# Short rows of dummy products in TensorE's waits: a decoder layer on one core

## The edit

Four entries named `warm` are put into TensorE's list: 12 products before the turn of x1 of batch 0 (`turn x1T 0`), 8 before the turn of the linear attention's output of batch 1 (`turn aoT 1`), 8 before its output projection (`attended 1`), and 8 before the first scores of pass 1 (`maxima 1 0`). Each product is of two 128 x 128 bf16 identities into a bank for gathered values that holds no open sum; bank 7 is taken before bank 6, and where the bank has been used, TensorE waits until its values have been read. The four places use bank 7 before its first values, so there is no such wait. No other engine's list is changed; no stage changes its place among the others.

```diff
 PE_ORDER = """
-kv 1 2, keys 0 0, turn x1T 0, keys 0 1, query 0, ...
-... qturn2 0 1, context 1 0,
-qturn2 0 2, turn aoT 1, qturn2 0 3, attended 1, probs 0 0 0, keys 1 0, values 0 0 0, qturn 1 0, qturn 1 1, qturn 1 2,
-qturn 1 3, maxima 1 0, kturn 1 0, ...
+kv 1 2, keys 0 0, warm 12, turn x1T 0, keys 0 1, query 0, ...
+... qturn2 0 1, context 1 0,
+qturn2 0 2, warm 8, turn aoT 1, qturn2 0 3, warm 8, attended 1, probs 0 0 0, keys 1 0, values 0 0 0,
+qturn 1 0, qturn 1 1, qturn 1 2, qturn 1 3, warm 8, maxima 1 0, kturn 1 0, ...
...
-            def keep_warm(steps):
+            def keep_warm(steps, into=6):
 
                 for _ in range(steps):
-                    pe.matmul(banks[6][:, 0:P], m["identb"][:, :], m["identb"][:, :], start=True, stop=True)
+                    pe.matmul(banks[into][:, 0:P], m["identb"][:, :], m["identb"][:, :], start=True, stop=True)
...
+                open_values, taken = [0, 0], [0, 0]
+
                 def values(j, g, k):
 
+                    open_values[g] = K - 1 - k
+                    taken[g] = 2 * j + g + 1
...
+                def warm(steps):
+
+                    free = [g for g in (1, 0) if open_values[g] == 0]
+                    if free:
+                        g = free[0]
+                        if taken[g]:
+
+                            pe.wait_ge(s["pv_emptied"], taken[g])
+                        keep_warm(steps, 6 + g)
```

More of the change, by code:

```diff
@@ L101 @@
 PE_ORDER = """
-kv 1 2, keys 0 0, turn x1T 0, keys 0 1, query 0, kturn 0 0, kv 1 3, kturn 0 1, qturn 0 0, qturn 0 1, qturn 0 2,
-maxima 0 0, qturn 0 3, maxima 0 1, maxima 0 2, q 1, sum 1, maxima 0 3, qturn2 0 0, linear 1, qturn2 0 1, context 1 0,
-qturn2 0 2, turn aoT 1, qturn2 0 3, attended 1, probs 0 0 0, keys 1 0, values 0 0 0, qturn 1 0, qturn 1 1, qturn 1 2,
-qturn 1 3, maxima 1 0, kturn 1 0, probs 0 0 1, maxima 1 1, probs 0 1 0, turn x1T 1, values 0 0 1, maxima 1 2,
-qturn2 1 0, keys 1 1, qturn2 1 1, probs 0 1 1, values 0 1 0, maxima 1 3, query 1, norm 0 0, kturn 1 1, qturn2 1 2,
@@ L107 @@
[L107 to L111, removed]
@@ L112 @@
-qturn2 3 3, norm 2 0, probs 3 0 0, values 2 1 1, probs 3 0 1, values 3 0 0, norm 2 1, turn x2T 0, probs 3 1 0,
-values 3 0 1, route 0, experts 1, probs 3 1 1, values 3 1 0, experts 2, values 3 1 1, norm 3 0, norm 3 1, experts 3,
-turn oxT 1, experts 2, project 1, experts 4, experts 5, turn x2T 1, experts 1, route 1, experts 4"""
+kv 1 2, keys 0 0, warm 12, turn x1T 0, keys 0 1, query 0, kturn 0 0, kv 1 3, kturn 0 1, qturn 0 0, qturn 0 1,
+qturn 0 2, maxima 0 0, qturn 0 3, maxima 0 1, maxima 0 2, q 1, sum 1, maxima 0 3, qturn2 0 0, linear 1, qturn2 0 1,
@@ new lines @@
+context 1 0, qturn2 0 2, warm 8, turn aoT 1, qturn2 0 3, warm 8, attended 1, probs 0 0 0, keys 1 0, values 0 0 0,
+qturn 1 0, qturn 1 1, qturn 1 2, qturn 1 3, warm 8, maxima 1 0, kturn 1 0, probs 0 0 1, maxima 1 1, probs 0 1 0,
+turn x1T 1, values 0 0 1, maxima 1 2, qturn2 1 0, keys 1 1, qturn2 1 1, probs 0 1 1, values 0 1 0, maxima 1 3,
+query 1, norm 0 0, kturn 1 1, qturn2 1 2, qturn2 1 3, values 0 1 1, qturn 2 0, qturn 2 1, qturn 2 2, maxima 2 0,
+probs 1 0 0, norm 0 1, probs 1 0 1, values 1 0 0, maxima 2 1, qturn2 2 0, qturn 2 3, probs 1 1 0, maxima 2 2,
@@ new lines @@
+values 1 0 1, qturn2 2 1, probs 1 1 1, values 1 1 0, maxima 2 3, qturn2 2 2, qturn 3 0, qturn 3 1, values 1 1 1,
+qturn2 2 3, qturn 3 2, norm 1 0, probs 2 0 0, maxima 3 0, probs 2 0 1, norm 1 1, qturn 3 3, qturn2 3 0, maxima 3 1,
+values 2 0 0, turn oxT 0, probs 2 1 0, values 2 0 1, maxima 3 2, values 2 1 0, probs 2 1 1, qturn2 3 1, maxima 3 3,
+qturn2 3 2, project 0, qturn2 3 3, norm 2 0, probs 3 0 0, values 2 1 1, probs 3 0 1, values 3 0 0, norm 2 1,
+turn x2T 0, probs 3 1 0, values 3 0 1, route 0, experts 1, probs 3 1 1, values 3 1 0, experts 2, values 3 1 1,
@@ L115 @@
+norm 3 0, norm 3 1, experts 3, turn oxT 1, experts 2, project 1, experts 4, experts 5, turn x2T 1, experts 1,
+route 1, experts 4"""
 ACT_ORDER = """
@@ L1548, in _ @@
             for stage, *at in FIRST:
-                if stage == "kv":
+                if stage == "warm":
+                    keep_warm(*at)
+                elif stage == "kv":
                     linear_kv(*at)
@@ L1781, in rest @@
                         norm(*at)
+                    elif stage == "warm":
+                        warm(*at)
                     elif stage == "project":
```

## What the kernel has to compute

```python
def linear_attention(x):                       # 16 heads of 16
    q, k, v = split_heads(layer_norm(x, gamma, beta) @ Wqkv)
    q, k = elu(q) + 1, elu(k) + 1
    out = (q @ (k.T @ v)) / (q @ k.sum(rows) + 1e-6)
    return x + merge(out) @ Wout
def cross_attention(x, ctx, mask):             # 16 heads of 16, 1024 keys
    s = (heads(x @ Wq + bq) @ heads(ctx @ Wk + bk).T) * 0.25
    return merge(softmax(where(mask, -inf, s)) @ heads(ctx @ Wv + bv)) @ Wp + bp
def experts(x):                                # top 2 of 8, widths 4 x 256, 4 x 512
    comb = normalised_top2(sigmoid(x @ router_w.T))
    return sum_e comb[:, e] * (relu(x @ W1[e]) ** 2 @ W2[e])
x = layernorm(x + linear_attention(x))
x = layernorm(x + cross_attention(x, ctx, mask))
x = layernorm(x + experts(x))
```

## Where the time went without the edit

| | before |
|---|---|
| time, median of 3 runs | 316.58 us (315.26 to 317.94) |
| the profiled execution, its own time | 317.82 us |
| its span | 316.1 us |
| mean granted TensorE clock | 0.95 |
| TensorE products, busy | 285.5 us (90%), 1895 |
| VectorE, busy | 238.3 us (75%) |
| ScalarE, busy | 151.5 us (48%) |
| chain that ended last | PE 66%, DVE 22%, issue 5%, ACT 3% |

### Profiler output for the unedited kernel

How to read it: one execution, slowest core, us unless ns; L and a number is a source line. 1 busy time by engine, 2 the same in 40 slices (tenths; PEclk the granted TensorE clock), 3 DMA queues, 4 the chain that set the end, 5 groups by cost and what they waited for, 6 DMA issues and landing times.

```text
span 316.1 us, 5455 instructions
## 1 busy us (share of the span) xinstructions
PE 285.5 (90%) x1895; PEld 231.5 (73%) x1895; DVE 238.3 (75%) x605; ACT 151.5 (48%) x279; POOL 83.0 (26%) x111
## 2 busy tenths in 40 slices
PE   4898888988899899999999999999999999999880
PEld 4777776777575654655679888889898998999670
DVE  6979755885897587889379899776677576576976
ACT  3486316132574496886853444334444444444330
POOL 4034153000596890400000000553524422000000
PEclk9999979595958999999999999999999999999997
DMA  6961400000023021200000000211121000000022
GB/s 182 310 169 8 136 0 0 2 0 0 3 74 95 0 84 51 68 1 1 2 0 2 0 3 0 66 55 48 35 68 34 2 0 4 0 0 2 1 69 73
DMA packets 18867, 13.02 MB, mean 41 GB/s; under 512 B 3856, under 2 KB 18704, under 8 KB 18704
## 3 DMA queue, kind: packets, MB, share of 16 engines
q1 hardware_dynamic: 18832, 12.60, 13.6%
HBM read 11.54 MB, written 1.05 MB: 40 GB/s over the span
## 4 chain that ended last, share of the span: by engine, by line
PE 66%; DVE 22%; issue 5%; ACT 3%; POOL 2%; DMA 1%; SPq 0%; DVEq 0%; ACTq 0%; POOLq 0%
PE bank L1447 29%; PE bank L1731 20%; PE bank L1628 4%; PE bank L1671 4%; DVE mx L1265 4%; PE bank L1646 3%; PE bank L1466 3%; PE bank L1583 2%; DVE st L1020 2%; DVE xr L1368 2%; DVE xr L1051 2%; DVE mterm L1351 1%; PE bank L1700 1%; DMA xr<-in_x 1%; DVE xtL L1061 1%
## 5 line engine op out<-in xcount | busy, mean ns | idle before, releaser
L953 ACT ACTIVATE xtf<-bank 128x512 f32<-128x512 f32 x48 | 28.8, 600 | 77.7 <-PE bank L1447 77.6
L1351 DVE TENSOR_TENSOR mterm<-xtf 128x512 f32<-128x512 f32 x48 | 35.8, 745 | 35.2 <-ACT xtf L953 35.0
L1265 DVE TENSOR_REDUCE mx<-bank 128x2 f32<-128x512 f32 x64 | 39.8, 686 | 11.7 <-PE bank L1628 11.6
L1731 PE MATMUL bank<-weH,qt 128*128 128x256 f32 x192 | 38.7, 284 | 1.0 <-DVE qt L1356 0.7
L1356 DVE TENSOR_TENSOR qt<-mterm,qt 128x512 fp32r<-128x512 f32 x48 | 34.6, 720 | 1.7
L1731 PEld LDWEIGHTS bank<-weH,qt 128*128 128x128 f32 x192 | 31.4, 190 | 3.3 <-DVE qt L1356 1.8
L961 ACT ACTIVATE qt<-xtf 128x512 fp32r<-128x512 f32 x48 | 30.5, 635 | 1.5
L716 POOL CAST weH<-raw 128x512 fp32r<-128x512 f32 x12 | 9.3, 771 | 82.1 <-PE bank L1731 82.1
L1731 PE MATMUL bank<-weL,qt 128*128 128x256 f32 x96 | 27.1, 282 | 0.0
L1368 DVE SCALAR_TENSOR_TENSOR xr<-bank,comb,xr 128x256 f32<-128x256 f32 x64 | 26.6, 476 | 0.5 <-PE bank L1731 0.4
L933 ACT ACTIVATE pr<-bank 128x512 f32<-128x512 f32 x32 | 16.6, 615 | 7.2 <-PE bank L1646 7.1
(11 more groups left out here) (231 smaller groups left out, 701.4 us busy)
## 6 DMA issues: line engine op xcount, KB each, us to landing
raw<-in_L_ffn_w SPq DMA_DIRECT2D x48, 128.0 KB, 2.2
xr<-in_x SPq DMA_DIRECT2D x8, 128.0 KB, 3.2
mterm<-in_mask_Bx1xSxS_bk SPq DMA_DIRECT2D x1, 1024.0 KB, 7.8
out<-xr SPq DMA_DIRECT2D x4, 256.0 KB, 2.2
raw<-in_L_attn_Wqkv SPq DMA_DIRECT2D x3, 256.0 KB, 3.8
cx<-in_ctx SPq DMA_DIRECT2D x2, 256.0 KB, 8.3
raw<-in_L_attn_Wout SPq DMA_DIRECT2D x1, 256.0 KB, 8.0
raw<-in_L_xattn_Wk SPq DMA_DIRECT2D x2, 128.0 KB, 5.4
```

Source lines behind the costliest of these rows:

```text
L953: act.activation(HID[:, n % 2, :], bank("h", n)[:, :], ACT.Relu).then_inc(s["act_emptied"], 1)
L1265: dve.tensor_reduce(m["mx"][:, i, first:first + 3:2, 0], bank("smax", j, i, n)[:, :].rearrange("p (h k) -> p h k", h=2), AX.X, ALU.max).th ...
L1351: chain(dve.tensor_tensor(HLOW[:, n % 2, :], HID[:, n % 2, :], HID[:, n % 2, :], ALU.mult))
L1731: ins = pe.matmul(y, {"H": HHI, "L": HLO}[x_][:, n % 2, i * P:(i + 1) * P], expert_weights(y_, u)[:, D:2 * D], start=(k == 0 and p == 0 an ...
```

## A guess before measuring

Between 36 and 105 us it took TensorE and short VectorE chains as alternate bounds, with half clock after longer waits; 0.7 + 1.3 + 2.0 = 4.0 us, nearly all on the path, gave 312.8 us, range 308.0 to 317.0 us.

## Timing with the edit

Faster: a run takes 0.52% less time than it did.

| | before | after |
|---|---|---|
| time, median of 17 runs each | 316.58 us (315.26 to 318.23) | 314.80 us (313.25 to 318.75) |
| ratio | 1 | 0.9948 (95% interval 0.9930 to 0.9966) |
| the profiled execution, its own time | 317.82 us | 314.95 us |
| its span | 316.1 us | 313.2 us |
| mean granted clock in it | 0.950 | 0.960 |

What follows compares the result with a forecast made beforehand.

Steps and rivals of the forecast that it cites:

- the output projection of batch 1: Projection after a 1.17 us wait: full clock saves about 2.7 of 5.47 us; at chance 0.5, counted as 1.3 us.
- That the dummies cost nothing: All 36 dummy products, 0.060 us each, fit into the waits they stand in; direct cost about 0.
- the row before the scores of pass 1: Stretch from 88 to 96 us, TensorE busy throughout: full clock saves about 4 us; at chance 0.5, counted as 2.0 us.
- the row before the turn of x1 of batch 0 (x1T 0): Stretch after the 2.00 us wait: full clock saves about 1.5 us; at chance 0.45, counted as 0.7 us.
- the half clock during the maxima of pass 0: Half clock at 56 to 62 us: has no dummies and stays; its stretch may move; no size given.
- nearly all on the path: The 4.0 us gain shortens the kernel almost fully, as scores and values of pass 1 follow one another on TensorE.
- the way to a slower kernel: Short rows don't keep the clock, shifted waits make one new fall: 319.0 us; slower by over 1% had chance 0.05.

Runs made afterwards that it cites:

- a fifth row: The changed kernel plus 16 dummy products in the 1.18 us wait before the first query turn of pass 2: 314.35 us, ratio 0.9912.

## Review

### Why the prediction was right or wrong

The prediction said 312.8 us, faster by 3.8 us; it was 314.8 us, faster by about 1.7 us. The direction was right and the size twice too large. Of the three places priced (the turn of x1 of batch 0, the projection, the scores), the dummies bought time at one.

**The main cause of the measured gain** is the clock of the output projection of batch 1. With two rows of 8 dummies in the waits ahead of it, TensorE was granted 2.4 GHz there in all four traces of kernels that had both rows, and 1.2 GHz for a part or all of it in the four traces of kernels that had not; the time from the projection's start to the next scores fell from 12.20 us to 9.80 us, 2.4 us. A kernel with these two rows alone took 314.52 us beside 316.64 us (ratio 0.9939, 0.9914 to 0.9964), which is the whole of the change's gain (0.9948, 0.9930 to 0.9966). The prediction's size for it when it works, 2.7 us, was near the 2.4 us measured; its chance of 0.5 looks low beside four traces of four. So this term, counted at 1.3 us, brought about 2 us, and by luck hid a part of what the other two missed. One row right before the projection, without the one before the turn of the attention's output, took 315.56 us, about half of the gain (ratio 0.9965, 0.9931 to 0.9999); in its trace the clock had fallen before the row came.

**That the dummies cost nothing** was right: before the projection there were 0.46 us of dummies and 0.70 us of remaining wait where 1.17 us of wait had been, and from the projection to the scores it took 9.80 us with the row before the scores and 9.84 us without.

**The step that failed first: the row before the scores of pass 1**, counted at 2.0 us, half of the sum. It was worth nothing that can be measured: the granted clock was still 0.50 from 84 to 88 us in the changed kernel, and the change without this row took 314.31 us beside the change's 314.80 us. The error that the traces show is in the size. The prediction took the busy TensorE of that stretch for the bound and halved 8 us to 4 us. In the one trace where the clock held there, from the scores to the norm took 16.58 us, against 18.50 us before: 1.9 us, not 4. At full clock VectorE, which takes the maxima, was busy 3.93 of 4 us from 84 to 88 us and TensorE 3.53 us, and the chain of waits ran over VectorE: it had become the bound. The sign stood in the kernel before, where VectorE was busy 3.93 of 4 us from 88 to 92 us at half clock too. Whether the chance of 0.5 was wrong is open: of the two traced executions with this row, both with the projection's rows as well, the clock held in one and fell in the other. And 0.8 us of the 1.9 us came without it: with the projection's rows alone the fall there was shorter, and the stretch took 17.67 us.

**The second: the row before the turn of x1 of batch 0 (x1T 0)**, counted at 0.7 us. In its own stretch it seems to work: in four traces with the row that stretch took 11.15 to 11.18 us, in three of four without it 12.1 to 12.4 us (in the fourth 11.17 us). But the kernel with this row alone took 316.85 us, no less than the 316.64 us of before, and beside the projection's two rows it added nothing either: 314.31 us with it, 314.52 us without. In all four traces with the row the half clock during the maxima of pass 0 came earlier, which the prediction had said might move, and in three it also lasted longer, which it had not priced: the stretch that holds it took 21.4 us in place of 20.8 us.

**The third: "nearly all on the path".** The work was on the path, and the traced execution of the changed kernel was 5.5 us ahead at the norm of pass 0, at 99 us (0.4 us of it stood before x1T 0 and need not be the change's). But a new fall came at the second half of pass 1 and the start of pass 2, where the kernel before has none in either of two traces: 0.76 over the window from 104 to 118 us in place of 1.00, which cost 2.6 us there. It stood in five of the six traces of kernels with some of the rows, at 1.2 to 2.6 us. The prediction had such a fall only as the way to a slower kernel, at a small chance, and did not take it off the likeliest case. A row of 16 more dummies in the wait of 1.18 us ahead of it did not cure it: 314.35 us, and a clock of 0.88 over that window. Its way to a slower kernel also doesn't add up as written: 36 dummies at 0.1 us and 2 us more make 322.2 us and not 319.0 us, if none lies in a wait; nothing else rests on it.

Why work that is shifted by some us, and is otherwise the same, loses its clock there was not settled. That the time goes with the clock is seen in 105 runs of all the kernels: the straight line through time against mean granted clock has a slope of -1.8 us for each 0.01 of clock, with a correlation of -0.93; the median clock went from 0.955 (41 runs of the kernel before) to 0.963 (the changed one), which by this line is 1.4 us of the 1.7 us. The Trainium skill, in "TensorE: Matmul & The Clock Gate", Part 1, says that the monitor behind the clock runs free of the kernel's start, so that equal kernels see it switch at different places. The traces agree as far as they go: with the same work up to there and no row, the clock after x1T 0 was 1.00 in one execution and 0.63 to 0.75 in three. By that rule whether a fall comes would be in part a matter of chance in each execution, and would give clusters of run times such as the kernel before has, 314.9 to 318.5 us. That is argued; no run tests it.

### What to carry to other kernels

Products that nobody reads cost nothing here in a wait of TensorE and can buy the clock of the dense work behind it; they pay where that work is long, dense and on the path, as the projection with 24 products, and where no other engine is as busy, as VectorE was at the scores. With two waits ahead of the dense work, here a row in each brought about twice what a row in the last alone did; the first alone was not tried. Multiply such a gain by the share of executions in which it appears, and take something off for falls that move: here several falls within 60 us were not independent terms of a sum. A single trace of each kernel can't tell which falls belong to it; look at the clocks and times of all runs, or take a second trace, before pricing them.

### What the runs showed of the hardware

- Without both of the projection's rows the clock fell with TensorE busy 2.4 of 4 us (68 to 72 us, then 0.51 to 0.69 from 72 to 76 us), around waits of at most 1.45 us. With these rows alone it stayed at 1.00 from 72 to 76 us, though TensorE had been busy only 2.15 us from 68 to 72 us: the busy share of a slice alone does not tell the two cases apart.
- The same kernel took 314.9 to 318.5 us, in groups that go with its mean granted clock: 0.960 at about 315.2 us, 0.955 at 316.5 us, 0.950 at 317.6 us, 0.942 at 318.4 us.
- Where the clock held in one stretch, the next fall came earlier: in the five traces with a full clock from 40 to 52 us (four by a row, one without), the slice from 52 to 56 us had 0.52 to 0.65; in the three others it had 0.83 to 0.95. A part of this is that the maxima themselves start up to 1.3 us sooner.
- VectorE was busy 3.93 of 4 us at the scores of pass 1 at either clock of TensorE: 88 to 92 us in the kernel before (0.50), 84 to 88 us in the kernel with a fifth row (1.00).
- From the query turn at 125.7 us on, in the kernel before, seven of eight traces took 190.3 to 190.4 us to the end, whatever had happened before; all the difference between these seven arose in the first 126 us. The eighth took 191.7 us, with 0.98 from 128 to 200 us where those seven had 1.00.
